# A recommender tower: tables looked up or gathered in the first step, the order of VectorE's Gram copy, and the last layer one

## The edit

In the first step six of the ten tables are looked up; the other four (1, 2, 10 and 12) are gathered as a fifth batch of the first two tiles, into the memory of `h2`. Their low parts, needed from the second step on, are made by GpSimd between its gathers of tile 0 and tile 1. The first step's transposes stand between its lookups. In later steps VectorE makes one-hot 7 before its Gram copy. In the last step layer one goes by chunks of its input, with four outputs open in banks of their own; the last tile's moves are issued by three engines, each after both halves of the Gram copy; layer two waits for each chunk of layer one alone.

```diff
+NX0 = 6
+GATHERED.append([(1, 1, 2), (10, 2, 2)])
...
+        rows_x = h2[:].rearrange("p c (a d) -> p (c a) d", d=D)
...
-        BY_POOL = BLOCKS[1::3]
-        BY_SP = [b for b in BLOCKS if b not in BY_POOL]
+        BY_POOL = [BLOCKS[4], BLOCKS[7], BLOCKS[1]]
+        BY_ACT = [BLOCKS[3], BLOCKS[6]]
+        BY_SP = [BLOCKS[2], BLOCKS[5], BLOCKS[0]]
...
+            sp.wait_ge(s_gact, NT)
+            sp.wait_ge(s_gdve, NT)
+            for b in BY_SP:
+                sp.dma_start(*pair_views(NT - 1, b)).then_inc(s_zsp[b[2]], 16)
...
-                for k in range(NB):
+                for k in range(NB + 1 if n < TS else NB):
                     if n >= TS:
-                        pool.wait_ge(s_rows, (n - TS) * NB + k + 1)
+                        pool.wait_ge(s_rows, rows_no(n - TS, k) + 1)
+                    elif n and k == NB:
+                        pool.wait_ge(s_rows, rows_no(0, NB) + 1)
...
+                if n == 0:
+                    for x in range(NX0, NX):
+                        pool.wait_ge(s_hi, x + 1)
+                        nc.gpsimd.tensor_sub(tab_lo[0:PK, x].rearrange("p k d -> p (k d)"), staged[x % NSTAGE][0:PK],
+                                             tab_hi[0:PK, x].rearrange("p k d -> p (k d)").bitcast(fp32)
+                                             ).then_inc(s_lopool, 1)
...
+            def layer_one_last(c):
+                i = NS - 1
+                if c == ZORDER[0]:
+                    pe.wait_ge(s_copied, len(DONE))
+                pe.wait_ge(s_zlo, i * ZC + ZORDER.index(c) + 1)
+                for n in range(H1C):
+                    for w, x in ((w1_hi, zh_hi), (w1_hi, zh_lo), (w1_lo, zh_hi)):
+                        last = nc.tensor.matmul(h1_out(i, n), w[:, c, n * P:(n + 1) * P], x[:, c, :],
+                                                start=(c == ZORDER[0] and w is w1_hi and x is zh_hi),
+                                                stop=(c == ZORDER[-1] and w is w1_lo))
+                    if c == ZORDER[-1]:
+                        last.then_inc(s_h1, 1)
...
             layer_two(NS - 2, 0)
-            for part in range(NG):
-                gram_products(NT - 1, part)
+            gram_products(NT - 1, 0)
+            gram_products(NT - 1, 1)
             layer_two(NS - 2, 1)
+            gram_products(NT - 1, 2)
+            gram_products(NT - 1, 3)
             layer_three(NS - 2)
+            for c in ZORDER:
+                layer_one_last(c)
             pe.wait_ge(s_ycopy, NS - 1)
-            layer_one(NS - 1, (0, 1, 2, 3))
...
             gram_out(NT - 1)
+            act.wait_ge(s_gdve, NT)
+            act.wait_ge(s_gact, NT)
+            for b in BY_ACT:
+                act.dma_start(*pair_views(NT - 1, b)).then_inc(s_zact[b[2]], 16)
             relu_two(NS - 2)
             copy_y(NS - 2)
             split_z(NS - 1)
...
-            for x in range(NX):
+            for x in range(NX0):
                 split_low(x)
                 make_onehot(0, x)
+            make_onehot(1, 0)
             add_w1()
-            make_onehot(1, 0)
             for i in range(NS):
                 if i >= 1:
                     make_onehot(i, 5)
                     make_onehot(i, 6)
+                    make_onehot(i, 7)
                     gram_out(TS * i - 1)
-                    make_onehot(i, 7)
                     make_onehot(i, 8)
                     make_onehot(i, 9)
```

More of the change, by code:

```diff
@@ L33 @@
 GATHERED = [[(3, 1, 4)], [(7, 2, 4)], [(0, 8, 2), (18, 1, 2)], [(14, 1, 4)]]
+NB = len(GATHERED)
+NX0 = 6
+GATHERED.append([(1, 1, 2), (10, 2, 2)])
 BATCH = [[f + n * step for f, step, count in runs for n in range(count)] for runs in GATHERED]
-NB = len(BATCH)
-assert sorted([f for b in BATCH for f in b] + list(LOOKED)) == list(range(F))
+assert sorted(BATCH[NB] + list(LOOKED[:NX0])) == sorted(LOOKED)
+assert sorted([f for b in BATCH[:NB] for f in b] + list(LOOKED)) == list(range(F))
 fp32 = mybir.dt.float32
@@ L45, in copy_order @@
 def copy_order():
-    begun = [("pair", 0, 0), ("pair", 0, 1)]
-    done = [("pair", 0, 0), ("pair", 0, 1)]
+    begun = [("pair", 0, 0)]
+    done = [("pair", 0, 0)]
     for i in range(NS):
@@ L51, in copy_order @@
         more = i + 1 < NS
[L52 to L55, removed]
+        if i == 0:
+            begun += [("rows", a, 0), ("pair", i, 1), ("rows", a, 1), ("rows", a, 2), ("dense", i, 0), ("pair", i, 2),
+                      ("rows", a, 3), ("rows", a, NB)]
+            done += [("rows", a, 0), ("rows", a, 1), ("pair", i, 1), ("rows", a, 2), ("dense", i, 0), ("rows", a, 3),
+                     ("pair", i, 2), ("rows", a, NB)]
+        else:
+            begun += [("pair", i, 2), ("rows", a, 0), ("pair", i, 3), ("rows", a, 1), ("rows", a, 2), ("dense", i, 0),
+                      ("pair", i, 4), ("rows", a, 3)]
+            done += [("pair", i, 2), ("rows", a, 0), ("rows", a, 1), ("pair", i, 3), ("rows", a, 2), ("dense", i, 0),
+                     ("rows", a, 3), ("pair", i, 4)]
         begun += [("pair", i + 1, 0)] * more + [("rows", b, 0), ("rows", b, 1)] + [("pair", i + 1, 1)] * more
-        begun += [("rows", b, 2), ("rows", b, 3)]
+        begun += [("rows", b, 2), ("rows", b, 3)] + [("rows", b, NB)] * (i == 0)
         done += [("rows", b, 0)] + [("pair", i + 1, 0)] * more + [("rows", b, 1)] + [("pair", i + 1, 1)] * more
-        done += [("rows", b, 2), ("rows", b, 3)]
+        done += [("rows", b, 2), ("rows", b, 3)] + [("rows", b, NB)] * (i == 0)
     assert sorted(begun) == sorted(done)
@@ L172, in build @@
         s_lo = sem("s_lo")
+        s_lopool = sem("s_lopool")
         s_wraw = [sem(f"s_wraw{m}") for m in range(2)]
@@ L180, in build @@
         s_gath = [[sem(f"s_gath{t}_{k}") for k in range(NB)] for t in range(TS)]
+        s_gathx = sem("s_gathx")
         s_dense = sem("s_dense")
@@ L189, in build @@
         s_zpool = [sem(f"s_zpool{c}") for c in range(NZ)]
+        s_zact = [sem(f"s_zact{c}") for c in range(NZ)]
+        s_zsp = [sem(f"s_zsp{c}") for c in range(NZ)]
         s_zhi = sem("s_zhi")
@@ L207, in h1_out @@
             if i == NS - 1:
-                return ps_g[n // 2][:, n % 2, 0:SB]
+                return [ps_t[0][:, 0:2, :], ps_t[1][:, 0:2, :], ps_t[2][:, 0:2, :]][n].rearrange(
+                    "p f s -> p (f s)") if n < 3 else ps_id[:, 0, :]
             return ps_g[0][:, n % 2, n // 2 * SB:(n // 2 + 1) * SB]
@@ L214, in build, with row_buffer, rows_no @@
         y_out = ps_g[0][:, 1, 0:2]
-        BY_POOL = BLOCKS[1::3]
-        BY_SP = [b for b in BLOCKS if b not in BY_POOL]
+        BY_POOL = [BLOCKS[4], BLOCKS[7], BLOCKS[1]]
+        BY_ACT = [BLOCKS[3], BLOCKS[6]]
+        BY_SP = [BLOCKS[2], BLOCKS[5], BLOCKS[0]]
+        assert sorted(BY_POOL + BY_ACT + BY_SP) == sorted(BLOCKS)
+        def row_buffer(n, k):
+            return rows_x if k == NB else rows[:, n % TS, k]
+        def rows_no(n, k):
+            return n * NB + min(n, TS) + k
         def pair_views(n, b):
@@ L224, in part_no, with pair_no @@
         def part_no(i, x, part):
-            return (i * NX + x) * NO + part
-        COPIED_BEFORE = [DONE.index(("pair", n // 2, NPX - 1) if n % 2 == 0 else ("rows", n, NB - 1)) + 1
-                         for n in range(NT)]
+            return (i * NX + x - (NX - NX0) * (i > 0)) * NO + part
+        def pair_no(i, pair):
+            return i * NPX + pair - (NX - NX0) // 2 * (i > 0)
+        COPIED_BEFORE = [DONE.index(("pair", n // 2, NPX - 1) if n % 2 == 0 and n else
+                                    ("rows", n, NB if n < TS else NB - 1)) + 1 for n in range(NT)]
         ZORDER = (0, 2, 3, 1)
@@ L265, in move_pairs @@
             def move_pairs(n, chunks):
-                for b in BY_SP if n == NT - 1 else BLOCKS:
+                for b in BLOCKS:
                     if b[2] in chunks:
@@ L277, in _ @@
                     load_dense(i + 1)
-                sp.wait_ge(s_gact, TS * i + 2)
-                sp.wait_ge(s_gdve, TS * i + 2)
-                move_pairs(TS * i + 1, (1, 2))
+                if i + 1 < NS:
+                    sp.wait_ge(s_gact, TS * i + 2)
+                    sp.wait_ge(s_gdve, TS * i + 2)
+                    move_pairs(TS * i + 1, (1, 2))
                 if i >= 1:
@@ L283, in _ @@
                 move_pairs(TS * i, (0,))
-                move_pairs(TS * i + 1, (0,))
+                if i + 1 < NS:
+                    move_pairs(TS * i + 1, (0,))
+            sp.wait_ge(s_gact, NT)
+            sp.wait_ge(s_gdve, NT)
+            for b in BY_SP:
+                sp.dma_start(*pair_views(NT - 1, b)).then_inc(s_zsp[b[2]], 16)
             sp.wait_ge(s_yready, 1)
@@ L298, in _ @@
             for n in range(NT):
-                for k in range(NB):
+                for k in range(NB + 1 if n < TS else NB):
                     if n >= TS:
-                        pool.wait_ge(s_rows, (n - TS) * NB + k + 1)
+                        pool.wait_ge(s_rows, rows_no(n - TS, k) + 1)
```

(121 more changed lines are left out.)

## What the kernel has to compute

```python
e = jnp.stack([tbl_0[ids[:, 0]], ..., tbl_25[ids[:, 25]]], axis=1)   # (2048, 26, 128)
sd = jnp.einsum('bfd,bd->bf', e, dense)
ss = jnp.einsum('bfd,bgd->bfg', e, e)
iu, ju = jnp.triu_indices(26, k=1)
h = jnp.concatenate([dense, sd, ss[:, iu, ju], dense], axis=1)
h = jnp.maximum(h @ W_top1 + b_top1, 0.0)     # 607 -> 512
h = jnp.maximum(h @ W_top2 + b_top2, 0.0)     # 512 -> 256
y = h @ W_top3                                # 256 -> 1
```

## The kernel as it stood

| what | value |
|---|---|
| time, median of 3 runs | 416.09 us (415.53 to 417.01) |
| the profiled execution | 417.26 us, its span 415.2 us |
| TensorE (PE) busy | 354.7 us, 85% |
| VectorE (DVE) busy | 261.5 us, 63% |
| ScalarE (ACT) busy | 194.3 us, 47% |
| GpSimd (POOL) busy | 253.5 us, 61% |
| chain that ended last | PE 71%, DVE 17%, ACT 4%, issue 4% |

### Profiler output for the unedited kernel

One profiled execution on the slowest core, in us unless ns is written; L12 is line 12 of the kernel. 1 busy time (PEld: TensorE's weight loads), 2 busy tenths in 40 slices (PEclk: granted clock), 3 DMA queues, 4 the chain that ended last, 5 costly groups with the idle time before them and its releaser, 6 DMA issues.

```text
span 415.2 us, 14015 instructions
## 1 busy us (share of the span) xinstructions
PE 354.7 (85%) x6329; PEld 327.6 (79%) x6329; DVE 261.5 (63%) x277; ACT 194.3 (47%) x300; POOL 253.5 (61%) x266
## 2 busy tenths in 40 slices
PE   0878978789998999799989999899988999858685
PEld 0767867678997898688978898789978899758574
DVE  3999886668647875668546865678647854831210
ACT  4347355355535364445454363545455552654311
POOL 6888777777777777777777657676666654000100
PEclk9999999789999999999998999999999999999859
DMA  8992254222223223222223113222222212100100
GB/s 195 231 236 70 54 139 123 69 62 56 62 73 77 60 53 80 68 68 54 62 77 78 48 39 84 55 63 54 55 66 69 51 36 64 21 9 8 23 13 1
DMA packets 21463, 29.14 MB, mean 70 GB/s; under 512 B 6624, under 2 KB 15358, under 8 KB 21404
## 3 DMA queue, kind: packets, MB, share of 16 engines
q0 software_dynamic: 8288, 16.84, 16.3%
q1 hardware_dynamic: 11852, 9.58, 9.9%
q10 hardware_dynamic: 1264, 1.84, 1.6%
HBM read 25.08 MB, written 0.01 MB: 60 GB/s over the span
## 4 chain that ended last, share of the span: by engine, by line
PE 71%; DVE 17%; ACT 4%; issue 4%; DMA 2%; SPq 1%; ACTq 0%; DVEq 0%
PE ps_t L345 18%; PE ps_t L346 16%; PE ps_g L378 13%; PE ps_g L398 12%; DVE onehot L683 9%; PE ps_t L355 6%; DVE gram L234 4%; PE ps_g L411 4%; PE ps_id L322 2%; DVE tab_lo L691 2%; PE ps_g L421 1%; DMA gram<-in_tbl 1%; SPq L268 1%; ACT vec L513 1%; ACT vec L505 1%
## 5 line engine op out<-in xcount | busy, mean ns | idle before, releaser
L303 POOL DMA_INDIRECT rows<-in_tbl,ids_all x256 | 250.9, 980 | 95.5 <-issue 72.6
L683 DVE TENSOR_TENSOR onehot<-ps_id,entry_f 125x1024 fp32r<-125x1024 f32 x160 | 188.6, 1218 | 35.1 <-PE ps_id L322 20.5
L345 PE MATMUL ps_t<-onehot,tab_hi 125*128 125x256 f32 x640 | 170.6, 300 | 35.5 <-DVE onehot L683 28.8
L346 PE MATMUL ps_t<-onehot,tab_lo 125*128 125x256 f32 x640 | 163.1, 288 | 0.0
L345 PEld LDWEIGHTS ps_t<-onehot,tab_hi 125*128 125x128 f32 x640 | 125.5, 196 | 44.3 <-issue 18.2
L346 PEld LDWEIGHTS ps_t<-onehot,tab_lo 125*128 125x128 f32 x640 | 126.1, 197 | 1.7
L505 ACT COPY vec<-ps_t 128x512 f32<-128x512 f32 (+1 forms) x80 | 78.5, 1030 | 34.9 <-PE ps_t L355 33.4
L378 PE MATMUL ps_g<-vec 128*26 128x26 f32 x4096 | 54.2, 192 | 8.8 <-issue 4.5
L378 PEld LDWEIGHTS ps_g<-vec 128*26 128x26 f32 x4096 | 44.9, 103 | 20.3 <-issue 10.7
L234 DVE COPY gram<-ps_g 26x832 f32<-26x832 f32 x32 | 32.8, 1024 | 44.1 <-PE ps_g L378 43.7
L513 ACT COPY vec<-ps_t 128x512 f32<-128x512 f32 x25 | 29.9, 1195 | 49.8 <-PE ps_t L346 49.7
(11 more groups left out here) (48 smaller groups left out, 258.2 us busy)
## 6 DMA issues: line engine op xcount, KB each, us to landing
rows<-in_tbl,ids_all POOLq DMA_INDIRECT x256
gram<-in_tbl SPq DMA_DIRECT2D x6, 448.0 KB
vec<-in_tbl SPq DMA_DIRECT2D x4, 448.0 KB
wraw<-in_W_top ACTq DMA_DIRECT2D x7, 256.0 KB, 4.1
zh_lo<-gram SPq DMA_DIRECT2D x32, 36.0 KB
rows_d<-in_r_dense_features SPq DMA_DIRECT2D x32, 32.0 KB
zh_lo<-gram SPq DMA_DIRECT2D x16, 31.5 KB
zh_lo<-gram SPq DMA_DIRECT2D x15, 28.0 KB
```

What stands on the lines that cost most here:

```text
L303: pool.indirect_dma_start(out=rows[:, n % TS, k, slot, :], out_offset=None, in_=tables[f], in_offset=bass.IndirectOffsetOnAxis(ap=ids_all[ ...
L345: nc.tensor.matmul(o, tab_hi[0:PK, x, b, :], onehot[0:PK, part, k, :], start=(b == 0), stop=False)
L346: last = nc.tensor.matmul(o, tab_lo[0:PK, x, b, :], onehot[0:PK, part, k, :], start=False, stop=(b == NK - 1))
L683: last = nc.vector.tensor_tensor(onehot[0:PK, part], ps_id[0:PK, x % 2:x % 2 + 1, :].broadcast_to((PK, HK, SB)), entry_f[0:PK, part * HK:( ...
```

## Expected

VectorE's table chain and GpSimd's gathers were taken to pace the first step, TensorE's one-hot waits to cost time in later ones. First step +2, one-hot order -8 and end -3 us summed to -9: 407 us, range 400 to 414.

## Measured

Change in run time: -3.0%.

| kernel | time, median | ratio to the kernel before (95% interval) |
|---|---|---|
| before | 416.55 us (415.53 to 417.48) | 1 |
| the change | 404.2 us (401.52 to 406.76) | 0.9703 (0.9635 to 0.9772) |

The kernel before has one run more here than in its table above. The change makes the kernel 3.0% faster, some 12.4 us. The profiled execution of after has a span of 402.7 us.

A forecast was written before the change was run, and what follows sets the result against it.

The forecast's parts named there:

- The one-hot's order: Steps after the first: TensorE waits for the one-hot behind VectorE's 2.06 us Gram copy; making it earlier gives -8 us altogether.
- the step before and the last: Steps outside the 110 to 366 us window: 1.5 us of the one-hot order's -8 us.
- The 7 us for the later steps: From 110 to 366 us: 7 of TensorE's 11.3 us of one-hot waits credited to the new order.
- The first step: First step: VectorE's chain loses some 14 us, but the gain is given to GpSimd's gathers and subtractions; +2 us.
- GpSimd's queue: First step: forty gathers from 3.55 us with six stalls are 59 us; subtractions and their wait add 5 to 9.
- the full stall: GpSimd's gathers: six take 1.85 us instead of 0.94 when VectorE's table split falls on them.
- the four subtractions: GpSimd ahead of tile 1: at VectorE's 1.13 us or twice that, with their wait for ScalarE, 5 to 9 us.
- landing, transposes and the copy some 3: First step, added after GpSimd's gathers and subtractions, before tile 1's Gram products: some 3 us.
- about 69: Time in us at which tile 1's Gram products start on TensorE, against 66.46 before.
- The end: Last step: last move issued some 2.5 us earlier, layer two starts earlier; -3 us.
- until about 395 us: Last step: layer one waits until then for ScalarE's ReLU and dense split, behind its two DMA issues.
- The way to slower: First step: GpSimd's subtractions and wait take 15 us, tile 1 at 77 us, clock low through second step: 419 us; slower 0.10.

## Afterwards

### Why the prediction was right

The kernel takes 404.2 us where 416.55 were measured before; the forecast was 407 us, 400 to 414. The sign, the parts and the mechanisms held, but that the total came out within 3 us was partly luck: two terms were too small in opposite directions.

The main cause: in each step from the second on, VectorE now makes the one-hot of the eighth table (number 7) before its Gram copy instead of behind it. That reordering alone, with nothing else changed, brought the kernel to 399.5 us against 414.69, a ratio of 0.9643 (0.9598 to 0.9688): no less than the whole change (0.9703, 0.9635 to 0.9772).

- **The one-hot's order, forecast -8 us, measured -15.** The mechanism was as forecast: TensorE had waited for the one-hot behind a 2.06 us copy, and the later copy delayed nobody (the trace lists no wait of TensorE for it). With the reordering alone TensorE's wait for one-hots fell from 11.3 to 2.3 us over the six steps after the second. The mis-sized term is the one for the second step: of the -8 us, 1.5 were for "the step before and the last", and the second step alone became 5.1 us shorter. There TensorE had waited 2.84 us, and from then on ran at a granted clock of 0.69 and 0.63 for 10 us, a price that the forecast left out: the same instructions behind the wait took 8.2 us, and 6.3 us at a clock of 1.00 when the wait was gone. The 7 us for the later steps were short too: these gained 2.4 us each in the profiled executions, 14.6 in all. Of these 9.0 are the wait itself, and TensorE was busy 5.9 us less for the same products (244.3 us against 250.2). 2.4 of the 5.9 lie in the step from 191.96 to 238.16 us of the kernel before, whose granted clock was 0.96 where it is now 1.00; what makes the rest is open. The profiled executions show more than the medians do (20.2 us against 15): that of the kernel before, 417.26 us, was longer than the median of 414.69, and that with the reordering alone was the shortest of its four.
- **The first step, forecast +2 us, measured +4.6 within the whole change and +11.4 alone (by the ratios).** That VectorE's gain would go to GpSimd was right. With the old first step but the rest of the change the kernel took 397.62 us (0.9592); with the first step's change alone 427.28 us (1.0274). The forecast of GpSimd's queue held in sum: it put the last gather of tile 1 at 64 to 68 us, and it was over at 66.43. Its parts were off in opposite directions: only three gathers met the full stall, not six, and the four subtractions took 9.4 us, not 5 to 9, and that without any wait for ScalarE. The step that failed is "landing, transposes and the copy some 3": from there to tile 1's Gram products it took 6.1 us, to 72.56 us instead of "about 69". The rows' landing and the transposes took 2.4 us of it; then a lookup of the second step (16 products) stands before the Gram products in TensorE's order, and it ran from 68.87 to 72.63 us at a granted clock of 0.61 to 0.71, behind stops of 1.79 and 3.71 us for gathered rows. Moving the four subtractions from GpSimd to VectorE brought tile 1's Gram copy from 80.80 to 72.47 us, which shows that GpSimd's queue was the limit. The forecast counted nothing behind the first step. In the profiled executions the second step then took 22.2 us from tile 1's Gram copy to tile 2's, with a granted clock of 0.84 and 0.82 from 90 to 100 us, and 19.9 us at 1.00 with the old first step and the rest of the change; whether the new first step makes this difference was not tested.
- **The end, forecast -3 us, measured -2 to -3.** From the last Gram copy's start to the end it takes 23.8 us against 26.8: the last product of layer one ends 15.8 us behind that start against 17.8, and the rest gains 1.0. The moves do go out earlier, the last one 4.1 us behind the copy's start, where the one that the forecast read stood 6.3 us behind it: close to the forecast 2.5 us. (That one was the sixth of seven that SyncE issued, and GpSimd issued three beside them.) As forecast, ScalarE's two DMA issues stand ahead of the dense split, and it is this split, not the moves, that layer one starts on. But "until about 395 us" was too early an estimate by 1.4 us on the same scale (the dense half was ready 8.0 us behind the copy's start, not 6.6). 0.8 of it is layer three of the step before, which ran at a granted clock of 0.50 for 1.88 us where its like at the very end takes 1.07. Layer one's 48 products took 7.3 us rather than 9, since the clock came back after the first twelve (0.51 there, 1.00 behind them). Two errors of like size cancelled here.
- **The way to slower** that was named did show in part: the subtractions took 9.4 us, not 15, tile 1's Gram products came at 72.56 us, not 77, and the granted clock was low in stretches of the second step only. With the first step changed alone the kernel did become slower; the one-hot's order covered it.

The Trainium skill bears on two of these rows. "GPSIMD Engine Reference", section "Performance versus the Vector engine", gives a two-input elementwise operation of GpSimd about twice VectorE's time; here a table's subtraction took 2.34 us there against 1.13, so the trace agrees. "SBUF — State Buffer", section "Who interferes with whom", says that a VectorE instruction with two inputs in SBUF contends with a GpSimd instruction that reads SBUF; the trace agrees: a gather of 0.94 us took 1.85 us when it met VectorE's subtraction of two SBUF tensors, and 1.97 when the four subtractions were moved to VectorE. It goes the other way too: VectorE's sum of two weight tensors in SBUF, 0.68 us in the kernel before, took 3.66 us beside GpSimd's subtractions.

### What to carry to other kernels

In an engine with one fixed order, look for an instruction whose inputs are ready while the engine is idle for another one ahead of it; putting the ready one first, if what it delays has nobody waiting, was worth 3.6% here for one moved line. A wait of TensorE is priced by what follows too: look at the granted clock of the stretch behind it, not at the idle time alone. Before work is moved to an engine that is off the path, run its queue forward with the new work in it: in the kernel before GpSimd had 13 us in hand for tile 1 (its last gather over at 46.8 us, its last transposes at 59.9), and four gathers more for each of two tiles and four subtractions took 19.6.

### What the runs showed that was not expected

A change that does no more than fill TensorE's stop with a one-hot also kept its clock up: after 2.84 us of waiting the granted clock fell to 0.69 and 0.63 for 10 us, and without the wait it stayed at 1.00 there. The other profiles agree: with the first step's change alone, which keeps the old order, a wait of 3.18 us at this place was followed by 0.50 from 85 to 90 us, and in all four kernels with the new order the clock is 1.00 in the two stretches of 5 us from tile 1's Gram copy on. A shorter stop did not always cost this: a later wait of 1.8 to 1.9 us for a one-hot was followed by 5 us at 0.66 in the kernel before and with the reordering alone, but by 1.00 with the new order, the new end and the old first step.
